# Pre-loop order, lane reads in two row parts, and the place of the spread matrices in a DTW-and-experts kernel

### What is the reference?

```python
def _pairwise_euclidean(a, b):
    aa, bb = sum(a*a, -1)[:, None], sum(b*b, -1)[None, :]
    return sqrt(maximum(aa + bb - 2.0 * a @ b.T, 0.0))
def _align_one(small, large):            # small: context, large: layernorm(x); 128 x 256 each
    D = _pairwise_euclidean(small, large)
    R = _dtw_cost(D)                     # R[i,j] = D[i,j] + min(up, left, diagonal)
    i_idx, j_idx, valid = _backtrack(R, 128, 128)
    return zeros(128, 256).at[j_idx].add(small[i_idx] * valid[:, None])
x = x + tanh(g_xattn) * vmap(_align_one)(ctx, layernorm(x))
h = layernorm(x)
# 8 experts and a shared one: silu(h @ W1 + b1) @ W2 + b2; gate = sqrt(softplus(h @ routing + bias)), top 2 of 8
x = x + tanh(g_ffn) * (shared(h) + sum(gate_e * expert_e(h)))
```

### What does the change do?

GpSimd forms the token norms in place of VectorE. The half norms are dropped: the transposed context is evacuated with a factor of 2, `minus` and `avg` take the factors, and the root's scale goes from -2 to -1. The order before the loop changes on VectorE, GpSimd and TensorE, and TensorE gets two more filler matmuls before and between the turns (4+3+1+2 for 4+2, ten for six). Each of the 4 lane reads becomes two, of rows 0 to 16 and 16 to 64, with a semaphore each, and the loop waits for the second part at step 2q+16. The two spread matrices are made earlier in ScalarE's program. The declaration of `chalf` goes too.

```diff
@@ -219,10 +218,10 @@
         lane_c, consts, dall_init = sem("lane_c"), sem("consts"), sem("dall_init")
         x_in = [sem(f"x_in{b}") for b in range(B)]
         c_in = [sem(f"c_in{b}") for b in range(B)]
-        sent, dall, minus_r, xnT2_r = sem("sent"), [sem(f"dall{q}") for q in range(QB)], sem("minus_r"), sem("xnT2_r")
+        sent, dall, minus_r, xnT2_r = sem("sent"), [[sem(f"dall{q}{c}") for c in range(2)] for q in range(QB)], sem("minus_r"), sem("xnT2_r")
         w_in, gates_in, small_in, late_in = sem("w_in"), sem("gates_in"), sem("small_in"), sem("late_in")
-        room_r, chalf_r, bbh_r, std_r, sq1_r, psum0_r, wsum0_r, ws0_r, ws3_r, spread_r = (sem(n) for n in (
-            "room_r", "chalf_r", "bbh_r", "std_r", "sq1_r", "psum0_r", "wsum0_r", "ws0_r", "ws3_r", "spread_r"))
+        room_r, bbh_r, std_r, sq1_r, psum0_r, wsum0_r, ws0_r, ws3_r, spread_r = (sem(n) for n in (
+            "room_r", "bbh_r", "std_r", "sq1_r", "psum0_r", "wsum0_r", "ws0_r", "ws3_r", "spread_r"))
         lanes, ready0 = sem("lanes"), sem("ready0")
         stat_r, aggr_r, ve, rs, xn_r, bb_r = (sem(n) for n in (
             "stat_r", "aggr_r", "ve", "rs", "xn_r", "bb_r"))
...
@@ -302,11 +301,14 @@
             eng.dma_start(lane_rows[:, 2 * b:2 * b + 2, :, :].rearrange("q s r w -> (s r) q w"),
                           dist[:, b, :].rearrange("p (q w) -> p q w", w=W)).then_inc(sent, 16)
 
-        def receive(eng, q):
+        def receive(eng, q, c):
 
             eng.wait_ge(sent, 16 * B)
             eng.wait_ge(dall_init, 2)
-            eng.dma_start(Dall[q::SIDE, LAG * q:LAG * q + HS, 1:W + 1], lane_rows[q, :, :, :]).then_inc(dall[q], 16)
+            a, z = PARTED[c], PARTED[c + 1]
+            eng.dma_start(Dall[q::SIDE, LAG * q + a:LAG * q + z, 1:W + 1], lane_rows[q, :, a:z, :]).then_inc(dall[q][c], 16)
+
+        PARTED = (0, 16, HS)
 
         @block.sync
         def _(sync):
...
@@ -319,8 +321,9 @@
                 sync.dma_start(w1f[:, k, 0:E, :], rW1[:, P * k:P * k + P, :].rearrange("e p h -> p e h")).then_inc(w1_in, 16)
             for b in range(B - 1):
                 send(sync, b)
-            receive(sync, 0)
-            receive(sync, 2)
+            for c in range(2):
+                receive(sync, 0, c)
+                receive(sync, 2, c)
 
             sync.dma_start(b1row[0:E, :], rb1).then_inc(small_in, 16)
             sync.dma_start(b1row[E:NE, :], sb1.rearrange("(a h) -> a h", a=1)).then_inc(small_in, 16)
...
@@ -356,7 +359,7 @@
                                     base=0, pattern=[[-1, P]], channel_multiplier=1).then_inc(consts, 1)
             nc.gpsimd.memset(ones[:, :], 1.0).then_inc(consts, 1)
             pool.wait_ge(consts, 3)
-            nc.gpsimd.tensor_scalar(minus[:, :], ident[:, :], -1.0, None, ALU.mult).then_inc(minus_r, 1)
+            nc.gpsimd.tensor_scalar(minus[:, :], ident[:, :], -float(DM), None, ALU.mult).then_inc(minus_r, 1)
             nc.gpsimd.iota(steps[:, :, :], pattern=[[int(STEP), GROUP * S]], base=0, channel_multiplier=0,
                            allow_small_or_imprecise_dtypes=True).then_inc(consts, 1)
             nc.gpsimd.memset(gather[:, 0, :, :], 0.0).then_inc(room_r, 1)
...
@@ -368,23 +371,35 @@
                 pool.wait_ge(ve, b + 1)
                 nc.gpsimd.tensor_tensor(rstd[:, b:b + 1], var2[:, b:b + 1], neghalf[:, 0:1], ALU.pow).then_inc(rs, 1)
 
+            def token_norms(b):
+
+                pool.wait_ge(rs, b + 1)
+                nc.gpsimd.tensor_tensor(bb[:, b:b + 1], mv[:, b, 1:2], rstd[:, b:b + 1], ALU.mult).then_inc(bbh_r, 1)
+                pool.wait_ge(bbh_r, b + 1)
+                nc.gpsimd.tensor_tensor(bb[:, b:b + 1], bb[:, b:b + 1], rstd[:, b:b + 1], ALU.mult).then_inc(bb_r, 1)
+
             root_of(0)
+            token_norms(0)
             root_of(1)
+            token_norms(1)
+            root_of(2)
+            root_of(3)
+            token_norms(2)
+            token_norms(3)
             nc.gpsimd.memset(gather[:, 1, :, :], 0.0).then_inc(room_r, 1)
-            root_of(2)
             nc.gpsimd.memset(place_row[:, :, :], 0.0).then_inc(room_r, 1)
-            root_of(3)
 
             nc.gpsimd.tensor_scalar(xsq[:, :], mv[:, :, 1], float(DM), None, ALU.mult).then_inc(xsq_r, 1)
 
-            nc.gpsimd.memset(avg[:, :], -1.0 / DM).then_inc(avg_r, 1)
+            nc.gpsimd.memset(avg[:, :], -0.5 / DM).then_inc(avg_r, 1)
             nc.gpsimd.memset(half[:, :], 0.5).then_inc(consts, 1)
             nc.gpsimd.iota(rank[:, :, :], pattern=[[0, B], [-1, E]], base=E, channel_multiplier=0,
                            allow_small_or_imprecise_dtypes=True).then_inc(consts, 1)
             pool.wait_ge(rs, B)
             nc.gpsimd.tensor_tensor(std[:, :], var2[:, :], rstd[:, :], ALU.mult).then_inc(std_r, 1)
-            receive(pool, 1)
-            receive(pool, 3)
+            for c in range(2):
+                receive(pool, 1, c)
+                receive(pool, 3, c)
 
             count = [0]
 
...
@@ -488,7 +503,7 @@
             def evacuate_c(b):
 
                 act.wait_ge(cT_ps, b + 1)
-                nc.scalar.copy(cT[:, b, :], pCT[b % 2]).then_inc(cT_r, 1)
+                nc.scalar.mul(cT[:, b, :], pCT[b % 2], 2.0).then_inc(cT_r, 1)
 
             def evacuate_x(b):
                 act.wait_ge(xnT_ps, b + 1)
...
@@ -497,8 +512,8 @@
             def roots(b):
 
                 act.wait_ge(d2_r, b + 1)
-                nc.scalar.activation(dist[0:HS, b, :], d2[0:HS, b, :], ACT.Sqrt, scale=-2.0).then_inc(dst_r, 1)
-                nc.scalar.activation(dist[HS:S, b, ::-1], d2[HS:S, b, :], ACT.Sqrt, scale=-2.0).then_inc(dst_r, 1)
+                nc.scalar.activation(dist[0:HS, b, :], d2[0:HS, b, :], ACT.Sqrt, scale=-1.0).then_inc(dst_r, 1)
+                nc.scalar.activation(dist[HS:S, b, ::-1], d2[HS:S, b, :], ACT.Sqrt, scale=-1.0).then_inc(dst_r, 1)
 
             def turned_high(i):
                 act.wait_ge(turn_ps, i + 1)
...
@@ -647,10 +662,12 @@
             first_identity()
             first_weights_high()
             turned_weights()
+            spreads(0)
             for k in range(2):
                 second_squares(k)
             small_squares()
             all_squares()
+            spreads(1)
             for n in range(KT * (NE // TRIO)):
                 first_weights_low(n)
             identities()
...
@@ -672,8 +689,6 @@
                 second_weights(k)
                 bias_part(k + 1)
                 second_weights_high(k)
-            for k in range(2):
-                spreads(k)
 
             nc.scalar.preload_act_table_set("natural_log_exp_and_others")
             act.wait_ge(prep_c, 3)
...
@@ -772,16 +787,18 @@
 
             raise_clock(4)
             turn_context(0)
+            raise_clock(3)
+            turn_context(1)
+            raise_clock(1)
+            turn_tokens(0)
+            token_norms(0)
+            square_distances(0)
+            turn_context(2)
+            turn_tokens(1)
+            token_norms(1)
+            turn_context(3)
             raise_clock(2)
-            turn_tokens(0)
-            turn_context(1)
-            token_norms(0)
-            turn_tokens(1)
-            turn_context(2)
-            square_distances(0)
-            turn_context(3)
             turn_tokens(2)
-            token_norms(1)
             square_distances(1)
             turn_tokens(3)
             token_norms(2)
...
@@ -1053,45 +1070,26 @@
                 nc.vector.tensor_scalar(xn[:, b, :], xt[:, b, :], mv[:, b, 0:1], rstd[:, b:b + 1],
                                         ALU.subtract, ALU.mult).then_inc(xn_r, 1)
 
-            def token_norms(b):
-
-                nc.vector.scalar_tensor_tensor(out=bb[:, b:b + 1], in0=mv[:, b, 1:2], scalar=DM / 2.0, in1=rstd[:, b:b + 1],
-                                               op0=ALU.mult, op1=ALU.mult).then_inc(bbh_r, 1)
-                dve.wait_ge(bbh_r, b + 1)
-                nc.vector.tensor_tensor(bb[:, b:b + 1], bb[:, b:b + 1], rstd[:, b:b + 1], ALU.mult).then_inc(bb_r, 1)
-
-            def half_norms(b):
-                dve.wait_ge(sq_r, b + 1)
-                nc.vector.tensor_scalar(chalf[:, b:b + 1], csq[:, b:b + 1], 0.5, None, ALU.mult).then_inc(chalf_r, 1)
-
             def guard(b):
                 dve.wait_ge(ab_r, b + 1)
-                dve.wait_ge(chalf_r, b + 1)
-                nc.vector.tensor_scalar(d2[:, b, :], pAB[b], chalf[:, b:b + 1], 0.0, ALU.subtract, ALU.min).then_inc(d2_r, 1)
+                dve.wait_ge(sq_r, b + 1)
+                nc.vector.tensor_scalar(d2[:, b, :], pAB[b], csq[:, b:b + 1], 0.0, ALU.subtract, ALU.min).then_inc(d2_r, 1)
 
             def evacuate_x(b):
                 dve.wait_ge(xnT_ps, b + 1)
                 nc.vector.tensor_copy(xnT[:, b, :], pXT[b % 2]).then_inc(xnT_r, 1)
 
             stats(0)
+            normalise(0)
             stats(1)
-            normalise(0)
-            token_norms(0)
-            half_norms(0)
+            evacuate_x(0)
```

(16 more changed lines are left out.)

### What does the profiler show before the change?

One profiled execution on the slowest core, in us unless ns is written; L12 is line 12 of the kernel. 1 busy time (PEld: TensorE's weight loads), 2 busy tenths in 40 slices (PEclk: granted clock), 3 DMA queues, 4 the chain that ended last, 5 costly groups with the idle time before them and its releaser, 6 DMA issues.

```text
span 112.2 us, 2179 instructions; the slowest of 8 cores (110.3 to 112.2 us)
## 1 busy us (share of the span) xinstructions
PE 83.9 (75%) x574; PEld 61.1 (54%) x574; DVE 94.1 (84%) x578; ACT 64.3 (57%) x124; POOL 39.3 (35%) x74
## 2 busy tenths in 40 slices
PE   3989933039979977683559888498998975999960
PEld 3779933018946644352348776495643643656730
DVE  5777770499999999999999988758599999996991
ACT  0837659770925368999991000035399896696500
POOL 7686009600038500034000396100205847043700
PEclk9999997555589999997555899959999999999999
DMA  2979334885000000000000000000000000000005
GB/s 71 233 207 283 48 50 58 53 226 194 3 3 0 3 0 0 3 6 0 3 9 1 0 0 0 6 0 0 0 0 0 6 3 0 0 0 0 0 0 187
DMA packets 9199, 4.64 MB, mean 41 GB/s; under 512 B 4090, under 2 KB 9156, under 8 KB 9188
## 3 DMA queue, kind: packets, MB, share of 16 engines
q1 hardware_dynamic: 7700, 3.53, 14.2%
q10 hardware_dynamic: 1392, 0.85, 2.5%
q0 software_dynamic: 96, 0.14, 0.9%
HBM read 3.70 MB, written 0.79 MB: 40 GB/s over the span
## 4 chain that ended last, share of the span: by engine, by line
DVE 51%; PE 24%; issue 10%; DMA 9%; POOL 1%; SPq 1%; DVEq 1%; ACT 1%; POOLq 0%
DVE arena L1173 10%; PE bank L967 10%; DVE arena L1184 8%; PE bank L1019 8%; DMA Dall<-lane_rows 5%; DVE junk L1253 5%; DVE arena L1181 5%; DMA xt<-x 4%; DVE DF L1155 4%; DVE xt L1387 4%; DVE LF L1160 4%; PE bank L737 2%; DVE junk L1266 1%; DVE code L1219 1%; PE bank L945 1%
## 5 line engine op out<-in xcount | busy, mean ns | idle before, releaser
L1181 DVE TENSOR_TENSOR_SCAN arena<-arena,Dall 128x33 f32<-128x33 f32 x70 | 15.4, 220 | 5.0 <-DMA Dall<-lane_rows 5.0
L862 PE MATMUL bank<-DF,gather 128*128 128x128 f16 x64 | 11.5, 242 | 10.4 <-DVE LF L1160 10.4
L1019 PE MATMUL bank<-w,Dall 128*128 128x256 f16 x108 | 14.0, 273 | 2.6 <-DVE xt L1387 2.1
L397 POOL TENSOR_TENSOR Dall<-turned,Dall 128x512 f16<-128x512 f32 x9 | 10.4, 1161 | 15.4 <-ACT turned L710 15.4
L862 PEld LDWEIGHTS bank<-DF,gather 128*128 128x128 f16 x64 | 6.9, 109 | 14.5 <-DVE DF L1155 12.6
L737 PE MATMUL bank<-ident,ones 128*128 128x128 f32 x60 | 13.0, 377 | 2.1 <-POOL ones L357 1.8
L1173 DVE TENSOR_TENSOR arena<-arena 128x32 f32<-128x32 f32 x70 | 14.3, 204 | 0.0
L1019 PEld LDWEIGHTS bank<-w,Dall 128*128 128x128 f16 x108 | 9.6, 98 | 6.9 <-DVE xt L1387 2.8
L737 PEld LDWEIGHTS bank<-ident,ones 128*128 128x128 f32 x60 | 11.7, 279 | 2.7 <-POOL ones L357 1.8
L1387 DVE SCALAR_TENSOR_TENSOR xt<-bank,gout,xt 128x256 f32<-128x256 f32 x32 | 13.0, 476 | 0.1
L967 PE MATMUL bank<-xT,w 128*128 128x512 f16 x54 | 12.7, 380 | 0.3 <-ACT xT L505 0.3
(11 more groups left out here) (264 smaller groups left out, 202.7 us busy)
## 6 DMA issues: line engine op xcount, KB each, us to landing
w1f<-L_ffn_rW SPq DMA_DIRECT2D x2, 512.0 KB, 6.7
w2f<-L_ffn_rW SPq DMA_DIRECT2D x1, 1024.0 KB, 7.4
xt<-x SPq DMA_DIRECT2D x4, 128.0 KB, 4.0
ct<-ctx ACTq DMA_DIRECT2D x4, 128.0 KB, 4.4
out<-xt SPq DMA_DIRECT2D x2, 128.0 KB, 1.7
out<-xt ACTq DMA_DIRECT2D x2, 128.0 KB, 1.8
lane_rows<-dist SPq DMA_DIRECT2D x3, 64.0 KB, 1.9
w1f<-L_ffn_sW SPq DMA_DIRECT2D x1, 128.0 KB, 4.8
```

Source lines behind the costliest of these rows:

```text
L397: return nc.gpsimd.tensor_tensor(o, whole, high, ALU.subtract)
L862: mm = nc.tensor.matmul(pFlags[:, :, W * q:W * q + W], gather[:, kind, q, lanes_of], flags[:, rows, :], start=(n == 2 and kind == 0), stop ...
L1019: mm = nc.tensor.matmul(pY[s][k], halves[:, s % 3, a, S * k:S * k + S], w2[:, b, expert[s], :], start=(k % 2 == 0 and (a, b) == (0, 0)), s ...
L1181: nc.vector.tensor_tensor_scan(R[:, t + 1, :], M[:, t, :], Dall[:, t, :], BIG, ALU.min, ALU.add).then_inc(costs, 1)
```

### How long did it take before?

| what | value |
|---|---|
| median of 3 runs | 114.88 us (114.3 to 115.61) |
| profiled execution, own time | 115.09 us |
| its span, slowest core | 112.2 us (cores: 110.3 to 112.2) |
| VectorE busy | 94.1 us, 84% |
| TensorE busy, matmuls | 83.9 us, 75% |
| ScalarE busy | 64.3 us, 57% |
| GpSimd busy | 39.3 us, 35% |
| DMA share of the chain that ended last | 9% |
| of it, `Dall<-lane_rows` | 5% |

### What was predicted before the run?

The prediction took the path before the loop, through VectorE, TensorE, the last write and the lane reads into VectorE's serial 70-step loop, as the bound; 2.1 + 0.6 = 2.7 us saved gave 112.2 us, within 110.8 to 114.2.

### Did it help?

New time over old: 0.9706, so faster.

| what | before | changed |
|---|---|---|
| median | 114.84 us | 111.5 us |
| range | 114.3 to 115.61 (4 runs) | 110.86 to 112.58 (4 runs) |
| ratio, 95% interval | | 0.9706 (0.9639 to 0.9772) |
| span of the profiled execution, slowest core | 112.2 us | 110.8 us (cores 106.6 to 110.8) |
| its own time | 115.09 us | 112.58 us |

The kernel is 2.9% faster, 3.3 us. The profiled execution of the changed kernel took 1.1 us more than the median, with two cores (1 and 5, one on each die) at 110.8 and 110.5 us and the others at 106.6 to 109.4.

A forecast was written before the change was run, and what follows sets the result against it.

The forecast's parts named there:

- A microsecond saved before the loop moves the end by as much: Before VectorE's 70-step loop: time saved there moves the end equally, because the loop is one serial VectorE chain.
- The split gives 2.1 us: Lane reads: first scan near 18.9 instead of 20.17, block 1's part near 20.2 instead of 22.39; about 2.1 us gained.
- The order before the loop gives 0.6 us net: Before the loop: twelve tiny VectorE operations go, TensorE may speed up sooner, against work added to the chain; 0.6 us net.
- Moving the spread matrices gives nothing: ScalarE's 3.70 us of spread matrices, ending at 58.16, are used only after the loop, so moving them gains nothing.
- The other side, eight issues holding back w2: Order delays last root some 1.5 us, eight read issues hold back block 1 and w2: about 116.3 us; slower 0.07.
- The sum: Whole kernel: split 2.1 plus order 0.6 gives 2.7 us saved, so 112.2 us.

### Why was the prediction right, and where a term missed?

The main cause of the 3.3 us is that VectorE's serial loop starts earlier, because the first 16 rows of each lane block are waited for instead of all 64. With the reads whole again and all else changed, the kernel took 113.26 us instead of 111.5, and the loop ended 2.79 us later. What the other changes bring without the split is 1.5 us (ratio 0.9871, 0.9801 to 0.9941). Of this 0.83 us stands at the loop's end (56.27 us against 57.10); where the rest comes from is not shown.

- *A microsecond saved before the loop moves the end by as much.* Right down to the loop's end: the third scan starts 3.29 us earlier and the last scan 3.62 us earlier (means over the cores). Of this 2.93 us is left at the last lookup of the walk. Where the split was added to the kernel before and nothing else, it did not hold: the last scan came 2.36 us earlier, the time fell by 1.0 us.
- *The split gives 2.1 us.* Right in its mechanism, and somewhat low. At the third scan it gave 2.35 us when added alone (22.02 to 19.67) and 2.73 us on top of the new order (21.46 to 18.73). The forecast took the 2.4 us of a 64 KB write as the landing of a 16 KB part, and from issue to first scan 2.30 and 2.46 us were measured. What it had too long is GpSimd's first part for block 1, put at 3.4 us after its issue (16.76 to 20.2). It landed after 2.37 us with the split alone and after 3.23 us in the changed kernel, so that the third scan hardly waited any more (0.06 us on the mean, 0.87 before).
- *The order before the loop gives 0.6 us net.* About right at the third scan, but not in the way it was forecast: 0.56 us with whole reads (22.02 to 21.46) and 0.94 us with the split (19.67 to 18.73). The reads are issued 1.25 us earlier, and about half of it is the last write, issued 0.58 us earlier. The other half was not in the sum: reads follow the last write after 1.86 us instead of 2.53. That interval is 2.52 us with the old order and the split, and 1.91 to 2.09 us in five variants of the changed kernel that keep the new order, so it belongs to the order. With whole reads most of it is lost again, and with the split about a third. From issue to first scan whole reads take 4.54 us in the new order and 3.65 us in the old one, and GpSimd's first part lands after 3.23 us instead of 2.37. Why is open. The last three writes are issued at the same distances in both orders (0.93 and 0.68 us, against 0.94 and 0.68), so it is not that they overlap less. The fillers carry 0.2 to 0.5 us: without those between the turns the reads were issued at 15.65 us, with them at 15.14 to 15.42 us in five kernels.
- *Moving the spread matrices gives nothing.* This failed. It holds only while the loop ends where it did. They ended at 58.16 us on the core that was read, and were wanted after the loop. With the split alone the loop ended 2.36 us earlier on the mean, and on the slowest core the table matmuls stood 3.40 us for the spread matrices. That kernel gained 1.0 us of its 2.4, partly for this reason. Back at their old place in the changed kernel they made TensorE wait 2.2 to 3.4 us on four of the eight cores. The ratios, 0.9753 against 0.9706, have overlapping intervals, so that the price at the median stays open.
- *The other side, eight issues holding back w2.* It exists and is small. The issues of SyncE's reads take 2.8 to 3.2 us instead of 1.4, so that w2 is issued no earlier although the loop is. In one execution, which took 112.58 us, two cores started on w2 at 30.15 and 30.79 us, TensorE then worked at a granted clock of 0.50, and VectorE waited 2.3 to 2.6 us more than usual after the loop. With the six small loads moved ahead of the lane writes no core of the profiled execution had that wait, and the kernel took 111.05 us. The difference to 111.5 us is within the intervals.
- *The sum.* 2.1 + 0.6 gave 2.7 us and 112.2 us, against 3.3 us and 111.5 us. At the third scan 3.29 us were measured for the 2.7. The term that was too small is the split's, by 0.25 to 0.6 us; the order's came out between 0.56 and 0.94 us. The place of the spread matrices, priced at nothing, let the gain pass, and a few tenths are lost again after the loop. The interval of the ratio is 0.8 us to either side, so the times alone do not tell 2.7 from 3.3 us. The stages do.

The Trainium skill, "DMA: Bandwidth & Descriptors", section "Anatomy of one DMA — SWDGE (gpsimd) path", gives a transfer issued by GpSimd a fixed part of about 2.0 us and a part by bytes at 436 GB/s. The fixed part agrees with the traces here: GpSimd's first part of 16 KB landed after 2.37 us with the split alone. By that fit, as an estimate, 64 KB would take 2.15 us and 16 KB 2.04 us, so that the split would give 0.1 us to that part. The traces show 5.31 us for GpSimd's whole read against 2.37 us, and the measurement decides: these transfers are made of rows of 128 B (32 columns of fp32). The same page's "Specifications" ask for 512 B or more for full rate, and the trace agrees in that the rows cost far more than their bytes; no run varied their length.

### What carries over to other kernels?

Where a serial loop reads a buffer row by row, load the rows of its first steps in transfers of their own, and wait for the rest at the step that needs it; but check that nothing large is in flight beside the rest. After pulling a serial loop forward, look at every side engine that used to end just before it: here ScalarE's last work and the weight chain behind a load surfaced at once, on some cores. Order the issues on a queue by when they are needed: each small issue in front of a large load, 0.3 to 0.8 us here, moves that load, and a small load left behind a large one can be late as well. With w2 issued ahead of the small loads TensorE waited 5.2 to 7.9 us for the routing weights.

### What did the runs show of the hardware that was not expected?

Until some time before the loop TensorE ran fp32 turns at 0.63 us a pair and afterwards at 0.38 us, while the granted clock in the records was 1.00 throughout (windows 0 to 5, 5 to 8 and 8 to 13 us). The moment differs between cores of one execution of the kernel before: on three cores a pair took 0.38 us at 5.8 to 6.6 us, on four others it took 0.63 us until 10 us. With the filler matmuls it comes between 5.3 and 8.8 us on all eight. The pace can also fall back: with the split alone one core took 0.38 us at 5.7 us, 0.63 us from 8.2 to 10.1 us and 0.38 us again at 11.6 us. The Trainium skill, "TensorE: Matmul & The Clock Gate", section "What's actually happening", says that a gate sets TensorE's rate by how busy it has lately been; the durations agree with that, the granted clock in the records does not show it here.

Two transfers in flight together stretched each other. GpSimd's reads of 48 KB took 4.6 us in the changed kernel, mostly without the w2 load, and 6.9 us beside its 1 MB when w2 was issued ahead of SyncE's second parts (means over the cores; 10.3 us on one core). The w2 load itself then took 9.2 us instead of 6.9. Issued 3.5 us earlier, it landed only 1.2 us earlier, at 26.7 us against 27.8.

An 8 KB packet of the instruction queue changed its place with the order before the loop. On the slowest cores of the two kernels with the old order it starts at 14.3 and 14.6 us, takes 0.9 to 1.0 us and stands beside the last lane writes. On those of the six kernels with the new order it starts at 16.7 to 18.1 us, takes 0.3 to 0.65 us and stands beside the lane reads. That it delays the transfers it meets would fit the writes that land sooner and the reads that land later, but no run moved it alone, and on one of those cores the last write took 2.63 us without it.
